# Building stacked attention operands with TensorE picks in place of a DRAM bounce

**Profile.** How to read it: one execution, slowest core, us unless ns; L and a number is a source line. 1 busy time by engine, 2 the same in 40 slices (tenths; PEclk the granted TensorE clock), 3 DMA queues, 4 the chain that set the end, 5 groups by cost and what they waited for, 6 DMA issues and landing times.

```text
span 315.5 us, 5886 instructions; the slowest of 8 cores (313.3 to 315.5 us)
## 1 busy us (share of the span) xinstructions
PE 241.9 (77%) x2082; PEld 132.1 (42%) x2082; DVE 179.6 (57%) x477; ACT 156.4 (50%) x265; POOL 53.1 (17%) x122
## 2 busy tenths in 40 slices
PE   1414499999999673747999999989599878759574
PEld 1313265554554532522343444444243467535232
DVE  6894385666785354289757766357262464351531
ACT  2202046666667943310488877767547454403232
POOL 8950010000002021010110002012011110020100
PEclk9999999999999995595599999999956999996879
DMA  3039798000000134105100000300300000000000
GB/s 112 5 42 134 210 257 264 2 1 4 0 2 3 31 57 127 48 24 153 25 3 0 2 3 0 102 2 20 83 1 2 0 2 1 0 2 0 0 0 17
DMA packets 19938, 13.74 MB, mean 44 GB/s; under 512 B 4237, under 2 KB 19527, under 8 KB 19783
## 3 DMA queue, kind: packets, MB, share of 16 engines
q1 hardware_dynamic: 19287, 12.83, 16.6%
q10 hardware_dynamic: 624, 0.54, 0.6%
HBM read 8.83 MB, written 4.54 MB: 42 GB/s over the span
## 4 chain that ended last, share of the span: by engine, by line
PE 46%; DVE 16%; ACT 11%; DMA 11%; issue 9%; POOL 3%; SPq 2%; POOLq 0%; DVEq 0%; ACTq 0%
PE psum L771 8%; PE psum L801 8%; PE psum L733 5%; DVE mx L1273 4%; DVE parts L1353 4%; ACT E L1086 3%; DMA q_stack<-q_scratch 3%; ACT q_stack L1074 3%; DMA k_scratch<-parts 3%; PE psum L831 3%; DMA k_stack<-k_scratch 3%; PE psum L797 2%; PE psum L725 2%; PE psum L750 2%; PE psum L675 2%
## 5 line engine op out<-in xcount | busy, mean ns | idle before, releaser
L1273 DVE TENSOR_REDUCE mx<-psum 128x2 f32<-128x308 f32 (+5 forms) x176 | 94.0, 583 | 44.0 <-PE psum L729 10.9
L1086 ACT ACTIVATE E<-psum 128x1024 f32<-128x1024 f32 (+1 forms) x72 | 70.1, 976 | 30.5 <-PE psum L771 20.8
L1074 ACT COPY q_stack<-psum 2x512 bf16<-2x512 bf16 x48 | 27.5, 572 | 26.4 <-PE psum L750 25.7
L771 PE MATMUL psum<-q_stack,k_stack 114*128 114x256 bf16 (+1 forms) x224 | 35.9, 271 | 2.6 <-ACT E L1086 1.7
L733 PE MATMUL psum<-k_stack,q_stack 114*128 114x512 bf16 (+3 forms) x96 | 28.7, 338 | 7.8 <-DMA k_stack<-k_scratch 6.7
L801 PE MATMUL psum<-E,v_self 128*9 128x256 f32 (+1 forms) x448 | 32.8, 366 | 0.9 <-ACT acc_s L1094 0.5
L1504 POOL TENSOR_SCALAR nm<-mx 128x8 bf16<-128x8 f32 x24 | 5.7, 239 | 144.6 <-DVE mx L1273 92.1
L771 PEld LDWEIGHTS psum<-q_stack,k_stack 114*128 114x128 bf16 x224 | 20.4, 99 | 16.3 <-issue 4.8
L1033 ACT ACTIVATE fm<-psum,col 128x256 f32<-128x256 f32 x10 | 5.6, 563 | 31.9 <-PE psum L675 31.7
L729 PE MATMUL psum<-k_stack,q_stack 114*128 114x256 bf16 x64 | 14.8, 349 | 6.4 <-DVE mx L1273 2.8
L1492 POOL TENSOR_TENSOR rs<-ve,nhalf 128x2 f32<-128x2 f32 x17 | 12.2, 719 | 43.7 <-DVE ve L1227 43.6
(11 more groups left out here) (166 smaller groups left out, 385.6 us busy)
## 6 DMA issues: line engine op xcount, KB each, us to landing
q_stack<-q_scratch SPq DMA_DIRECT2D x12, 192.0 KB, 3.5
wset<-in_weights SPq DMA_DIRECT2D x1, 1664.0 KB, 15.9
k_stack<-k_scratch SPq DMA_DIRECT2D x8, 192.0 KB, 4.1
q_scratch<-parts SPq DMA_DIRECT2D x6, 192.0 KB, 2.7
bc<-in_bc SPq DMA_DIRECT2D x1, 960.0 KB, 11.1
wset<-in_weights SPq DMA_DIRECT2D x1, 832.0 KB, 8.2
q_scratch<-parts SPq DMA_DIRECT2D x6, 128.0 KB, 2.3
k_scratch<-parts SPq DMA_DIRECT2D x4, 192.0 KB, 3.4
```

What stands on the lines that cost most here:

```text
L771: mm = pe.matmul(ps[:, j * HT:j * HT + HT - q0], k, q, start=True, stop=not masked)
L1074: i = act.copy(q_stack[r:r + NEG, HALVES * a + hf, 4 * g + r // TILE_ROWS:4 * g + 4:2, :], ps.bitcast(BF16)[r:r + NEG, 0:2 * HT].rearrange ...
L1086: r = act.activation(e[:, :, 0:m], ps.rearrange("p (j t) -> p j t", j=4)[:, :, 0:m], ACT.Exp)
L1273: dve.tensor_reduce(o, src, AX.X, ALU.max).then_inc(frees(job), 1)
```

**Old kernel.**

| what | value |
| --- | --- |
| time, median of 3 runs | 318.49 us (317.73 to 320.73) |
| profiled execution: time, span of its slowest core | 317.34 us, 315.5 us |
| PE busy | 241.9 us, 77% |
| DVE, ACT, POOL busy | 57%, 50%, 17% |
| PE busy in 0 to 15, 15 to 30, 30 to 45, 45 to 60 us | 5.37, 4.78, 8.30, 14.41 us |
| one matmul of 114 rows x 256 columns, bf16 (L771), mean | 271 ns |
| other casts of 256 columns to parts (L1353) before 36 us | 0.28 us each |
| late on the chain: context scores of the first half's rounds (L738) / first of the second half's (L725) | 55.51 us / 63.26 us |
| three late loads (weights, broadcasts, weights), issue to landing | 8.2, 11.1, 15.9 us |

**Computes.**

```python
# block 0: 16 heads of 8, causal, self keys joined with context keys
qkv = _ln(x, g1, be1) @ w_qkv + b_qkv
ckv = context @ w_ckv + b_ckv
k = concatenate([k_self, k_ctx]); v = concatenate([v_self, v_ctx])
attn = softmax(where(mask, einsum('bhtd,bshd->bhts', q, k) * scale, -inf))
x = x + attn @ v;  x = x + gelu(_ln(_ln(x)) @ w1 + b1) @ w2 + b2
# block 1: self attention, cross attention, gated feed-forward
x = attention(ln32(x), ln32(x), Wq1, Wkv1, Wo1, bo1) + x
x = attention(ln32(x), context, Wq2, Wkv2, Wo2, bo2) + x
x = geglu_ff(ln32(x), ...) + x
# blocks 2 and 3: attention with one head, layer norms, two small layers
```

**Change tried.** Four operands (`PICKED`: the causal layer's first-half queries and keys, its context keys, and the self layer's second-half keys) no longer go through DRAM. ScalarE spreads the identity matrix into two sets of 0/1 selection matrices, for queries and for keys, in tiles that GpSimd clears first. For each picked operand and group of heads TensorE multiplies the selections with the three parts, two head pairs in one PSUM bank, and ScalarE or VectorE copies the rows into the stack (queries masked by head, keys with the rows of ones added). The clears of the other stacks are spread: most wait for earlier rounds' maxima. The late loads now wait for the first keys' and context keys' splits. The selections lie in tiles that are used later for other things. The diff, cut:

```diff
+PICKED = (("q", 0, 0), ("k", 0, 0), ("kc", 0), ("k", 1, 1))
+Q_SLOTS = ((0, 1, 2), (3, 4), (5,))
+K_SLOTS = ((0, 3, 5), (1, 4), (2,))
...
     def split(key, n, extra):
         add(key, "R", [mm(n), act(n, 2 if key[:2] == ("q", CAUSAL) else 1), dve(n)], extra)
+        if key in PICKED:
+            add(("mid", *key), None, [dve_sb(n, 2), ("DVE", SEM_HOP)], [key])
+            for g in range(GROUPS):
+                copy = [act(2 * HT, 2)] if key[0] == "q" else [act(2 * n)] if key == ("k", SELF, 1) else [dve(2 * n)]
+                add(("sel", *key, g), "R", [mm(n, 6, False)] + copy, [("mid", *key), ("sels",)])
+            return None
...
-    add(("later",), None, [("SP", 1.4)], [("stk", "q", CAUSAL, 1), ("stk", "kc", 0)], 9.0)
+    add(("later",), None, [("SP", 1.4)], [("mid", "k", CAUSAL, 0), ("mid", "kc", 0)], 16.0)
...
-    for key, time in ((("k", 0), 1.8), (("k", 1), 1.8), (("kc", 0), 1.1)):
-        add(("ones", *key), None, [("POOL", time)], [])
-    for i in range(3 * HALVES):
-        add(("qzero", i), None, [("POOL", 1.8)], [])
+    add(("selz",), None, [("POOL", 2.8)], [])
+    add(("sels",), None, [act(256, 7)], [("selz",)])
+    for key, time, after in ((("k", CAUSAL, 1), 0.9, None), (("k", SELF, 0), 0.9, ("nm", 0)), (("kc", 1), 0.6, ("nm", 0))):
+        add(("ones", *key), None, [("POOL", time)], [after])
+    for i in range(1, 3 * HALVES):
+        add(("qzero", i), None, [("POOL", 1.8)], [("nm", i - 1) if i > 1 else None])
...
+        def pe_pick(pe, job):
+
+            key, g = job[1:-1], job[-1]
+            o = op_no[key]
+            n = S if key[0] == "kc" else HT
+            pe.wait_ge(picks_set, 1)
+            for ready in (lead_ready, mid_ready, parts_ready):
+                pe.wait_ge(ready[o], 1)
+            ps = claim(pe, job)
+            for i in range(2):
+                for term in range(3):
+                    mm = pe.matmul(ps[:, i * n:(i + 1) * n], picks[0 if key[0] == "q" else 1][:, term, 2 * g + i, :],
+                                   parts[:, o, term, 0:n], start=(term == 0), stop=(term == 2))
+            mm.then_inc(fills(job), 1)
...
+            elif what == "sels":
+                act.wait_ge(consts, 5)
+                act.wait_ge(picks_cleared, 2)
+                src = identb.rearrange("p (h r) -> p h r", r=DH)
+                for side, slots in enumerate((Q_SLOTS, K_SLOTS)):
+                    rows_of = picks[side].rearrange("p k pr (par m) -> p k (pr par) m", par=2)
+                    for term in range(3):
+                        for k in slots[term]:
+                            i = act.copy(rows_of[:, term, :, NEG + k:NEG + k + KR - TERMS + 1:TERMS], src)
+                i.then_inc(picks_set, 1)
+            elif what == "sel":
+                key, g = job[1:-1], job[-1]
+                ps = await_bank(act, job)[0:STACK]
+                act.wait_ge(head_cols, 2)
+                if key[0] == "q":
+                    for par in range(2):
+                        i = act.mul(q_stack[0:STACK, HALVES * key[1] + key[2], 4 * g + par:4 * g + 4:2, :],
+                                    ps.rearrange("p (i t) -> p i t", i=2), own_head[0:STACK, par:par + 1])
+                else:
+                    i = act.activation(k_stack[0:STACK, key[1], 2 * g:2 * g + 2, cols(key[2])],
+                                       ps.rearrange("p (i t) -> p i t", i=2), IDN, bias=neg_rows[0:STACK, :])
+                i.then_inc(frees(job), 1)
...
+            elif what == "selz":
+                for b in picks_f:
+                    pool.memset(b, 0.0).then_inc(picks_cleared, 1)
```

More of the change, by code:

```diff
@@ L145, in first_half_chain @@
         job = job[1:]
+    if what == "sel":
+        return False
     return job[-1] == 0 and (what in ("att", "hid", "ffn", "bias", "wo", "gate", "lin")
@@ L198, in split @@
             [("mid", *key), ("qzero", HALVES * key[1] + key[2]) if key[0] == "q" else
-             ("ones", key[0], key[1] if key[0] == "k" else 0)], DMA_TIME)
+             ("ones", *key)], DMA_TIME)
         return ("stk", *key)
@@ L299, in plan, with there @@
     for c in range(ROUNDS):
-        a, hf, _ = round_of(c)
-        ready = [("stk", "q", a, hf)]
+        a, hf, g = round_of(c)
+        def there(*key):
+            return ("sel", *key, g) if key in PICKED else ("stk", *key)
+        ready = [there("q", a, hf)]
         if a == CAUSAL:
             ready.append(("mask",))
-            ready += [("stk", "k", a, h) for h in range(hf + 1)] + [("stk", "kc", 0)]
+            ready += [there("k", a, h) for h in range(hf + 1)] + [there("kc", 0)]
         elif a == CROSS:
-            ready += [("stk", "kc", 1)]
+            ready += [there("kc", 1)]
         units = []
@@ L311, in plan @@
             if a == SELF:
-                need += [("stk", "k", a, h) for h in ([u[1]] if u[2] == "half" else range(HALVES))]
+                need += [there("k", a, h) for h in ([u[1]] if u[2] == "half" else range(HALVES))]
             n = {"both": (u[1] + 1) * P + S, "ctx": 2 * S, "half": T,
@@ L442, in four_cross_attention_blocks @@
         kc_stack = sb("kc_stack", [P, 2, PAIRS, S], BF16)
+        own_head = sb("own_head", [P, 2])
+        neg_rows = sb("neg_rows", [P, 1])
         v_self = sb("v_self", [P, 2, NT, H, DH + 1])
@@ L471, in four_cross_attention_blocks @@
         vx_b = {a: sb("vx_b_" + a, [SB, D]) for a in "cd"}
-        probs = sb("probs", [P, OT, T])
-        probs_t = sb("probs_t", [P, OT, NT, P])
+        late = sb("late", [P, 2, OT * T])
+        probs = late[:, 0].rearrange("p (t k) -> p t k", t=OT)
+        probs_t = late[:, 1].rearrange("p (t k n) -> p t k n", t=OT, k=NT)
+        picks_f = [b[:, 0:3 * PAIRS * P // 2] for b in (hid0.rearrange("p f m t -> p (f m t)"),
+                                                       late.rearrange("p a t -> p (a t)"))]
+        picks = [b.bitcast(BF16).rearrange("p (k pr m) -> p k pr m", k=3, pr=PAIRS) for b in picks_f]
         lin_s = probs_t.rearrange("p t k n -> p (t k n)").rearrange("p (m t) -> p m t", m=FC)
@@ L528, in four_cross_attention_blocks @@
         q_zeroed = sem("q_zeroed")
+        picks_cleared = sem("picks_cleared")
+        head_cols = sem("head_cols")
+        picks_set = sem("picks_set")
         v_ones = sem("v_ones")
@@ L703, in pe_context_values, with await_operand @@
             mm.then_inc(fills(job), 1)
+        def await_operand(pe, key, g):
+            if key in PICKED:
+                await_taken(pe, ("sel", *key, g))
+            else:
+                pe.wait_ge(stacked[op_no[key]], STACKED)
+        def pe_pick(pe, job):
[11 more added lines that the diff above has]
+            mm.then_inc(fills(job), 1)
         def pe_scores_for_max(pe, job):
@@ L712, in pe_scores_for_max @@
             k = k_stack[0:STACK, min(a, 1), h // 2, :]
-            pe.wait_ge(stacked[op_no[("q", a, hf)]], STACKED)
+            await_operand(pe, ("q", a, hf), g)
             if a != CROSS and what != "ctx":
                 for b in ([i] if what == "half" else range(hf + 1) if a == CAUSAL else range(HALVES)):
-                    pe.wait_ge(stacked[op_no[("k", a, b)]], STACKED)
+                    await_operand(pe, ("k", a, b), g)
             if what in ("both", "ctx"):
-                pe.wait_ge(stacked[op_no[("kc", min(a, 1))]], STACKED)
+                await_operand(pe, ("kc", min(a, 1)), g)
             if a == CAUSAL:
@@ L929, in pe_job @@
                 pe_context_values(pe, job)
+            elif what == "sel":
+                pe_pick(pe, job)
             elif what == "S":
@@ L1319, in dve_job @@
             if what == "v_ones":
+                for par in range(2):
+                    dve.memset(own_head[TILE_ROWS * par:TILE_ROWS * par + TILE_ROWS, 0:1], 1.0 - par)
+                    dve.memset(own_head[TILE_ROWS * par:TILE_ROWS * par + TILE_ROWS, 1:2], float(par))
+                dve.memset(neg_rows[:, :], 0.0).then_inc(head_cols, 1)
+                dve.wait_ge(head_cols, 1)
+                dve.memset(neg_rows[0:NEG, :], 1.0)
+                dve.memset(neg_rows[TILE_ROWS:TILE_ROWS + NEG, :], 1.0).then_inc(head_cols, 1)
                 for buf in (v_self, vc_a, vc_b):
@@ L1356, in dve_job @@
                     .then_inc(parts_ready[o], 1)
+            elif what == "sel":
+                key, g = job[1:-1], job[-1]
+                n = S if key[0] == "kc" else HT
+                ps = await_bank(dve, job)[0:STACK, 0:2 * n].rearrange("p (i t) -> p i t", i=2)
+                dve.wait_ge(head_cols, 2)
+                o = kc_stack[0:STACK, key[1], 2 * g:2 * g + 2, :] if key[0] == "kc" \
+                    else k_stack[0:STACK, key[1], 2 * g:2 * g + 2, cols(key[2])]
+                dve.tensor_scalar(o, ps, neg_rows[0:STACK, :], None, ALU.add).then_inc(frees(job), 1)
             elif what == "vc":
@@ L1474, in pool_job @@
             if what == "ones":
-                buf = (k_stack if job[1] == "k" else kc_stack)[0:TILE_ROWS + NEG]
```

(12 more changed lines are left out.)

**Effect.** Faster: a run takes 2.8% less time than it did.

The changed kernel takes 310.33 us (310.09 to 311.06, 4 runs) against 319.61 us for the kernel before (4 runs): a ratio of 0.9715, 95% interval 0.9675 to 0.9755. By that ratio it is 9.1 us less (319.61 x 0.0285), where 19 us had been forecast. A few runs of some kernels fell in a slower state of the chip; they count in the medians given here, but not in the ratios. The profiled execution took a span of 308.2 us, against 315.5 us.

The account below looks back on a forecast made before the run. The prediction took a start-up wait, not an engine's throughput, to bound the kernel where the change acts. Its sum was 318.5 - 17 (earlier start) - 4 (self layer's second keys) + 2 (copies and moved clears) = 299.5 us, between 293 and 308.

Parts of the forecast that it names:

- the whole earlier start: At the kernel's start: with operands picked on TensorE and clears moved, first scores come 17 us earlier, all counted as gain.
- The long VectorE cast at the start: Ahead of the first scores: the 10.49 us cast, ending at 20.13 us, is held up by GpSimd's four q_stack clears.
- First scores near 19 us: At the start: splits done near 16 us, picks and copies 2 to 3 us, so first scores near 19 us, not 36.04.
- 2 us lost: First four rounds: some 10 us of ScalarE and VectorE copies, partly hidden, and the moved clears cost 2 us together.
- The moved clears as part of those 2 us: GpSimd clears moved behind later rounds' maxima: counted with the copies in the 2 us lost, without a separate size.
- 4 us for the self layer's second keys: Self layer, 141.22 to 147.14 us: a pick and copy near 1.7 us replace 5.9 us of write and read, saving 4 us.
- The way to no gain: Second half's bounce: big loads released earlier go ahead, its rounds start near 64 us instead of 58; 320 us; slower 0.02.

**Why the prediction was right in its direction and wrong in its size.**

- **The main cause.** The change moves four 1.8 us GpSimd clears of the query stacks (and a key stack's) out of the start as well as replacing the DRAM bounce by TensorE picks. With the clears moved alone, and every operand still bounced, the kernel took 0.9716 of the time of the kernel before (0.9623 to 0.9810); the whole change took 0.9715 (0.9675 to 0.9755). The moved clears are enough for the measured gain. With the picks alone, and the clears early, the ratio was 0.9888: they gain 3.6 us by themselves, and the four picked operands together nothing measurable on top of the moved clears. The forecast counted the whole earlier start as a gain, 17 of its 19 us, and so priced the picks' share of it in full.
- **The long VectorE cast at the start was held up by the clears: right.** It took 10.49 us before, 0.25 us after, 0.24 us with the clears moved alone, and 6.38 us in the changed kernel with the clears put back, ending there with the last clear. The Trainium skill, in "SBUF — State Buffer", section "Who interferes with whom", says that a VectorE cast can take the port pair that it shares with GpSimd and that the engine that comes second is then fully blocked; the trace agrees, with 12.33 to 18.71 us for the cast and 18.62 us for the end of the clears.
- **First scores near 19 us: right.** They ran at 19.79 us instead of 36.04 us. With the clears moved alone they ran at 27.75 us, so on core 4 (36.63 us before) 8.9 us of the head start are the clears' and a further 8.0 us the picks'; the picks with the clears left early brought them to 26.48 us.
- **"2 us lost" in the first four rounds: this step failed.** 8 us were lost there. The multi-head blocks run in 24 rounds, each with its row maxima; the lead over the kernel before in these maxima (core 4) fell from 16.9 us at the first round to 8.9 us at the fifth. The prediction counted the picks' copies as partly hidden, and did not count that the wait for DRAM had been filled. Under that wait the kernel before had made the first half's values and the second half's projections, splits and values; after, all of these but the second half's values ran within the first rounds, together with the picks. From the first scores to the fifth round's maxima TensorE had 4.8 us more work and 3.1 us more idle time. With the bounce kept and the clears moved, the first four rounds took 25.8 us, as before, against 33.8 us, and that kernel was level with the changed one at the fifth round (57.96 and 57.93 us). How the 8 us divide between picks and displaced preparation stays open: with the preparation put first the rounds still took 31.5 us but started 6.2 us later, and with three quarters of the causal picks left out they took 37.5 us, with TensorE idle for 3.13 us ahead of the fifth round's scores. In that last kernel the stretch to the fourth round's maxima was as long as with all picks (23.73 and 23.78 us).
- **The moved clears as part of those 2 us: wrong, they cost nothing.** In the kernel with the clears moved alone the first four rounds, which now hold most of them, took as long as before, 25.82 us against 25.77 us.
- **4 us for the self layer's second keys: wrong, they gave nothing.** The keys did arrive earlier, and the lead at that round grew by 3.6 us (8.8 to 12.4 us), but three rounds on it was 7.9 us. With these keys bounced again the kernel took 0.9633 of the time of the kernel before (0.9573 to 0.9694), no more than the change (0.9715). That kernel makes the second half's query projection and splits while it waits for the keys; the changed one makes them between its rounds. The 5.9 us of write and read that the forecast took for lost time were thus partly in use.
- **The way to no gain, big loads of weights going ahead of the second half's bounce: not what happened.** They were issued at 2.70 to 4.00 us, the DMA engines were idle again before 20 us, and that bounce was issued from 39.40 us on, when its splits came.

The sum with the measured terms, on core 4 of the two profiled executions: a lead of 16.9 us in the first maxima, 8 us of it given back by the fifth round and 2.4 us from the self layer on leave 6.4 us at the last round's maxima and 6.1 us in the core's span (314.3 to 308.2 us). The spans of the slowest cores differ by 7.3 us, and the timed runs, by their ratio, by 9.1 us; the forecast was 17 + 4 - 2 = 19 us.

**What to carry to other kernels.**

Ahead of pricing the removal of a wait, list what the other engines do under it: that work does not go away. Here it and the new path's own work took back 8 of 16.9 us. When a change has two parts, and one is only a move of cheap instructions, try that part alone; here moved memsets on an engine with time to spare gave as much as they did together with a new data path. A long instruction that ends together with another engine's run of memsets is a sign to move the memsets first.

**What the runs showed of the hardware.**

A VectorE cast from SBUF to SBUF did not get in between back-to-back GpSimd memsets: it waited through several of them, 10.49 us in the kernel before (until 20.13 us, memsets until 20.04 us) and 6.38 us in the changed kernel with the clears put back (until 18.71 us, memsets until 18.62 us), where such a cast takes 0.24 us with the clears moved away. The Trainium skill ("SBUF — State Buffer", section "SBUF: two separate sides") speaks of a lock for the whole of one instruction; in these traces the wait lasted for the whole run of memsets. VectorE work that reads PSUM did not wait: one such instruction took 0.38 us under the same run of clears, and the first four rounds, in which VectorE reads scores from PSUM, took 25.82 us with the moved clears beside them (every operand bounced) against 25.77 us without.

TensorE's granted clock differed between cores of one execution that ran the same program: in the kernel before it was 0.50 (1.2 GHz) on core 4 and 1.00 (2.4 GHz) on core 6 from 20 to 40 us, though TensorE had stood idle on both from about 11.7 to 21 us. The first scores, which waited for DRAM, ran at 36.63 and 36.04 us.
